# A state-space layer and a gated feed-forward in one kernel: x loaded by token halves, the dt work placed among the convolution steps, sums transposed between units, down weights scaled before they are split

## The chip, the cores and the metric

The kernel runs on one core of one Trainium2 chip. The metric is the device time of one execution in microseconds (us), lower is better; comparisons use the median of several runs.

## The reference

Input x has 4 sequences of 256 tokens with 512 features. The layer is x1 = layernorm(x + ssm(x)), out = layernorm(x1 + ffn(x1)). Cut to what matters:

```python
# ssm: HID 512, NH 128 heads of HD 64, DIN 8192, G 8 groups, N 128, chunk 32, conv of K 4 taps
zxbcdt = x @ in_proj_w.T                     # gate 8192 | xBC 8192 + 2*8*128 | dt 128
xBC = silu(causal_conv4(xBC) + conv_b)       # x, B, C
dt = softplus(dt + dt_bias);  A = -exp(A_log)
xs = x * dt;  cum = cumsum(A * dt)
# per head: y[i] = sum_{j<=i} (C_i . B_j) * exp(cum_i - cum_j) * xs[j] + D * x[i]
# (the reference does it by chunks of 32 and states carried between them)
y = y * silu(gate)
y = group_rmsnorm(y, 8 groups) * norm_w
return y @ out_proj_w.T
# ffn: I = 1376, integer weights with a scale per output row
g = x1 @ (gate_wq * gate_scale).T;  u = x1 @ (up_wq * up_scale).T
return (g * u) @ (down_wq * down_scale).T    # down_scale: one per output feature, 512
```

## The kernel before, in words

**Numbers in two parts.** Each fp32 product is made of three TensorE products. ScalarE (`act`) casts an operand to the matmul type (`x_hi`, `w_hi`), VectorE (`dve`) or GpSimd (`pool`) subtracts it from the original (`x_lo`, `w_lo`), and TensorE (`pe`) adds w_hi x_hi, w_hi x_lo and w_lo x_hi into one PSUM bank. A unit is the projection of 128 output features for 512 tokens (HALF): 4 chunks of features times 3 products, 12 matmuls (`project`, L1001).

**Order.** There is no planner: each engine has its own program written out by hand, and they meet in counting semaphores (`x.then_inc(s, 1)`, `wait_ge(s, n)`). Every DMA is issued by SyncE (`sp`) in one queue. The stages are:

1. *Start.* SP loads the dt weights, the transposed x in four chunks of 128 features by 1024 tokens (`x_raw`, which lies in the later tile `acc`), the first B/C weights, `dtp` (dt bias and A_log), the mask, the identity and the feed-forward scales. ScalarE casts chunk by chunk (L418), VectorE subtracts (L674), and TensorE projects dt for tokens 0 to 511 and then 512 to 1023 into the two halves of `ip` (L1028). ScalarE and VectorE read them (L433, L681) for softplus.
2. *Steps of B and C* (`conv_bc`, `step`, `bc_unit`). For s = 1 to 8 TensorE makes four units of group s's B and C weights; they go round the four banks of `ip` and `yp`. ScalarE applies the first tap (`tap0`, L441) and a tanh (L446), VectorE the other three taps (L691) and the SiLU (L697). From s = 2 on TensorE also makes the scores B.C of the group before (`group_scores`, L1042, L1044) into `df`, two units after it began the step; the first of them waits for the last SiLU of step s-1 (`silu_done`), which VectorE does after the first tap of step s. ScalarE copies the scores to `g_stage` (`stage_g`, L452), GpSimd multiplies them with the causal mask (`mask_g`, L334), and SP stores them. GpSimd also makes the low part of each step's weights (`split_lo`, L317). In the numbering of this text step s is the one in which TensorE makes the units of group s.
3. *dt.* softplus is log1p done with care for small arguments: VectorE makes t = (e + 1) - 1 (L723), adds 1 where t is zero to the logarithm and to t (L726, L728), takes 1/t in four pieces (L709), and GpSimd multiplies and adds (L351 to L355) and forms A dt (L357). In the kernel before the three passes stand between steps 2 and 3 on VectorE, and a reciprocal ahead of each of step 3's four units; the three GpSimd operations and the one after them stand ahead of the masks of group 1. The running sums come ahead of step 8 (L737).
4. *Step 9* makes the first x and gate units (only the two banks of `ip`: unit j waits until unit j-2 is read) and the scores of group 7. `dt_l` is transposed ahead of it into `tr` (L1067), the sums `dt_e` after it (L1084), then the first x block (`turn`, L1076). VectorE copies dt (L762), negates the sums (L777, `neg_cum_j`), and multiplies the turned x by dt (L757). `gate` (L750) frees the banks of `ip` for the main loop.
5. *Main loop*: 64 blocks of 128 features (`one`), and after each eight of them the norm and the output projection (`burst`, L1148). The diff doesn't touch it.
6. *Feed-forward.* For 11 blocks of 128 of the 1376 rows TensorE makes the gate and up units (`gate_up`); ScalarE copies the gate product out (`gate_out`), VectorE multiplies it with the up product (`times_up`). The down weights of each block are cast (`down_hi`, L607) and subtracted (`down_lo`, L922) on the way; blocks 8 to 10 (LATE = 8) lie in the space of x_hi and x_lo. Then `down` makes eight output tiles, each of three parts (4, 4 and 3 blocks, `h_split` and `h_rest`): 33 matmuls (L1205). VectorE multiplies each with `dsc`, the down scale spread to all partitions (L977), adds it to `acc` (L979), and normalizes (`moments`, `normalize`); GpSimd gives the inverse deviation and SP stores. `dsc` lies in the tile `sq` of the main loop and is loaded last.

The waits that the diff touches:

```python
pe.wait_ge(fh_done, 2 * FB + 1)       # before: all h products, ahead of the first down tile
dve.sem_inc(fo_free, 2)               # before: both banks given free only after that
sp.wait_ge(red_done, NG * TT + 1)     # the last sum of squares has read sq
```

Of the kernel before, what the change touches and what calls it, by code (L numbers as in the profile page):

```python
# [18 lines left out]
P = 128  # L19
# [30 lines left out]
def build(nc, hid_t, hid_n, dt_pack, bc_pack, in_pack, out_pack, gu_pack, down_pack, ffn_scale,  # L50
# [4 lines left out]
    with ExitStack() as ctx:  # L55
# [60 lines left out]
        x_in, c_in, acc_in, g_in = [sem(f"x_in{c}") for c in range(KC)], sem("c_in"), sem("acc_in"), sem("g_in")  # L116
# [27 lines left out]
        f_hi, f_lo, fd_hi, fd_lo = sem("f_hi"), sem("f_lo"), sem("fd_hi"), sem("fd_lo")  # L144
        fg_done, fu_done, fg_evac, fh_done = sem("fg_done"), sem("fu_done"), sem("fg_evac"), sem("fh_done")
        h_hi, h_lo, h_used, fo_done, fo_free, fo_step = (sem(n) for n in ("h_hi", "h_lo", "h_used", "fo_done", "fo_free", "fo_step"))
# [29 lines left out]
        def _(sp):  # L176
            sp.dma_start(w_raw[:, 0, 0:HID], dt_pack[:, 0:HID]).then_inc(raw_in[0], 16)
            for c in range(KC):
                sp.dma_start(x_raw[:, c, :], hid_t[:, c, :]).then_inc(x_in[c], 16)
            sp.dma_start(w_raw[:, 1, :], bc_pack[0]).then_inc(raw_in[1], 16)  # L180
            sp.dma_start(dtp[:, :], dt_pack[:, HID:HID + 2]).then_inc(c_in, 16)
# [21 lines left out]
            sp.wait_ge(x_lo_done, KC)  # L203
# [80 lines left out]
            load_gu(1, 1)  # L284
            load_down(0, 0)
# [22 lines left out]
        def _(pool):  # L308
# [37 lines left out]
            split_lo(3, 1, 1024, 10)  # L346
            mask_g(0, 0)
# [10 lines left out]
            with pool.Fori(2, 4) as pair:  # L358
                for par in range(2):
                    mask_g(pair * 2 + (par - 3), 1 - par)  # L360
                    split_lo(pair * 2 + (par + 1), 1 - par, 1024, 10)
# [49 lines left out]
        def _(act):  # L411
# [4 lines left out]
            for c in range(KC):  # L416
                act.wait_ge(x_in[c], 16)
                act.copy(r(x_hi[:, c, :]), x_raw[:, c, :]).then_inc(x_hi_done, 1)  # L418
# [10 lines left out]
            act.wait_ge(c_in, 16 * 4)  # L429
# [230 lines left out]
        def _(dve):  # L660
# [11 lines left out]
            for c in range(KC):  # L672
                dve.wait_ge(x_hi_done, c + 1)
                dve.tensor_tensor(r(x_lo[:, c, :]), x_raw[:, c, :], x_hi[:, c, :], ALU.subtract).then_inc(x_lo_done, 1)  # L674


            dve.wait_ge(c_in, 16 * 4)
# [24 lines left out]
            def conv_bc(s, par, first=False, reciprocals=False):  # L702

                for j in range(4):
                    if reciprocals:
                        if j == 0:
                            dve.wait_ge(dt_dve, 3)
                        o = dt_t[:, j * L:(j + 1) * L]
                        dve.reciprocal(o, o).then_inc(dt_dve, 1)  # L709
# [259 lines left out]
            for t in range(TT):  # L969
# [5 lines left out]
                if t == 0:  # L975
                    dve.wait_ge(dsc_in, 16)
# [291 lines left out]
```

## Time and profile before

| what | value |
|---|---|
| median of 3 runs | 1769.61 us (1769.25 to 1770.24) |
| the profiled execution, its own time | 1771.14 us |
| its span | 1769.3 us |
| TensorE busy | 1725.4 us, 98% of the span |
| VectorE, ScalarE, GpSimd busy | 1313.5, 992.0, 540.4 us |
| DMA | 159.6 MB, 90 GB/s over the span |

Busy time is the time in which an engine has an instruction in it. The matmuls are pipelined, so a busy TensorE is not one at its peak. The granted clock is TensorE's, 1.00 for the upper of its two levels (2.4 GHz) and 0.5 for the lower (1.2 GHz). The rows with a time in front give start and duration in us; in brackets stands how long the engine was idle before them and what ended it.

### The profile page before, as it was taken

The numbers are of one execution on the slowest core, as the hardware profiler recorded it, in microseconds if no ns is written. First come the engines' busy times: TensorE is split into PE (matmuls) and PEld (weight loads), VectorE is DVE, ScalarE is ACT, GpSimd is POOL, SyncE is SP. The second block draws the span as 40 slices with busy tenths as digits, with TensorE's granted clock in tenths as the row PEclk, the third lists the DMA queues.
The fourth block names the chain that finished last, engine by engine and source line by source line (L and its number), as shares of the span: only waits on it lengthen the run. The fifth ranks groups of instructions, "written<-read, shape, count | busy, mean of one in ns | idle before, by whom it ended". The sixth has DMA issues, their size and how long they took to land.

```text
span 1769.3 us, 33348 instructions
## 1 busy us (share of the span) xinstructions
PE 1725.4 (98%) x8672; PEld 1307.2 (74%) x8672; DVE 1313.5 (74%) x2040; ACT 992.0 (56%) x1985; POOL 540.4 (31%) x460
## 2 busy tenths in 40 slices
PE   7798999999999999999999999999999999899998
PEld 5687777777777777777777777777777777688876
DVE  5987788688868886888688868886888678873235
ACT  5355676467646764675477547654765476532221
POOL 2544443144313431343134313431343134210000
PEclk9999999999999999999999999999999999999999
DMA  4125444054405440544054405440543054202100
GB/s 155 60 90 160 128 117 118 13 129 119 113 13 130 120 110 13 131 123 107 13 133 121 107 13 133 120 107 16 131 121 106 18 130 112 72 34 66 43 24 36
DMA packets 175551, 159.58 MB, mean 90 GB/s; under 512 B 68896, under 2 KB 151072, under 8 KB 175392
## 3 DMA queue, kind: packets, MB, share of 16 engines
q1 hardware_dynamic: 175520, 159.22, 34.2%
q8 instruction: 13, 0.21, 0.0%
q14 instruction: 18, 0.15, 0.0%
HBM read 150.23 MB, written 8.91 MB: 90 GB/s over the span
## 4 chain that ended last, share of the span: by engine, by line
PE 83%; issue 4%; ACT 1%; DVE 1%; POOL 1%; ACTq 0%; POOLq 0%; DVEq 0%
PE ip L1001 46%; PE ip L1148 20%; PE yp L1098 10%; PE ip L1205 3%; PE tr L1076 3%; DVE red L841 1%; POOL work L381 1%; PE yp L1141 1%; ACT df L514 0%; ACT df L512 0%; DVE work L750 0%; ACT work L487 0%; ACT yt_hi L522 0%; ACT wo_hi L536 0%; PE tr L1122 0%
## 5 line engine op out<-in xcount | busy, mean ns | idle before, releaser
L1001 PE MATMUL ip<-x_hi,w_hi 128*128 128x512 f32 x1264 | 527.8, 418 | 3.3 <-DVE xc L691 1.7
L1001 PE MATMUL ip<-x_hi,w_lo 128*128 128x512 f32 x1264 | 502.5, 398 | 0.0
L1001 PE MATMUL ip<-x_lo,w_hi 128*128 128x512 f32 x1264 | 500.3, 396 | 0.0
L691 DVE SCALAR_TENSOR_TENSOR xc<-ip,prm,xc 128x510 f32<-128x510 f32 (+2 forms) x432 | 319.7, 740 | 166.9 <-ACT xc L441 165.7
L1001 PEld LDWEIGHTS ip<-x_hi,w_hi 128*128 128x128 f32 x1264 | 237.8, 188 | 91.5 <-issue 43.8
L1001 PEld LDWEIGHTS ip<-x_hi,w_lo 128*128 128x128 f32 x1264 | 238.7, 189 | 56.6
L788 DVE SCALAR_TENSOR_TENSOR m_sb<-df,g_sb 128x384 f32<-128x384 f32 x512 | 276.4, 550 | 5.2 <-ACT df L514 2.6
L1001 PEld LDWEIGHTS ip<-x_lo,w_hi 128*128 128x128 f32 x1264 | 239.8, 190 | 47.1
L441 ACT ACTIVATE xc<-ip,prm 128x512 f32<-128x512 f32 x144 | 111.9, 777 | 237.2 <-PE ip L1001 224.2
L512 ACT ACTIVATE df<-cum_i,neg_cum_j 128x256 f32<-128x256 f32 x512 | 239.2, 467 | 7.2 <-issue 5.5
L381 POOL TENSOR_TENSOR work<-work 128x512 f32 (+1 forms) x128 | 170.1, 1329 | 220.2 <-DVE work L795 219.4
L1098 PE MATMUL yp<-m_sb,xs 128*64 128x256 f32 (+1 forms) x2048 | 223.0, 339 | 5.3 <-DVE m_sb L788 5.3
L317 POOL TENSOR_TENSOR w_lo<-w_raw,w_hi 128x1024 fp32r<-128x1024 f32 x71 | 157.4, 2216 | 230.6 <-ACT w_hi L423 230.6
L1148 PE MATMUL ip<-wo_hi,yt_hi 128*128 128x512 f32 x512 | 206.9, 412 | 0.8 <-ACT yt_hi L522 0.8
L1098 PEld LDWEIGHTS yp<-m_sb,xs 128*64 128x64 f32 x2048 | 124.4, 136 | 110.0 <-issue 70.1
L522 ACT CAST yt_hi<-work 128x512 fp32r<-128x512 f32 x128 | 79.3, 620 | 222.2 <-PE ip L1148 207.3
L1148 PE MATMUL ip<-wo_hi,yt_lo 128*128 128x512 f32 x512 | 200.1, 399 | 0.0
L1148 PE MATMUL ip<-wo_lo,yt_hi 128*128 128x512 f32 x512 | 199.8, 398 | 0.0
L514 ACT ACTIVATE df<-cum_i,neg_cum_j 128x128 f32<-128x128 f32 x512 | 182.9, 357 | 0.0
L386 POOL TENSOR_TENSOR wo_lo<-wo_raw,wo_hi 128x512 f32 (+1 forms) x64 | 76.2, 1191 | 240.1 <-ACT wo_hi L536 240.1
L841 DVE TENSOR_REDUCE red<-sq 128x128 f32<-128x1024 f32 x64 | 127.3, 1989 | 11.7 <-ACT sq L560 11.5
L487 ACT ACTIVATE work<-ip 128x512 f32<-128x512 f32 x128 | 76.3, 597 | 104.3 <-PE ip L1001 98.4
(113 smaller groups left out, 2082.3 us busy)
## 6 DMA issues: line engine op xcount, KB each, us to landing
w_raw<-in_pack SPq DMA_DIRECT2D x64, 514.5 KB, 3.6
wo_raw<-out_pack SPq DMA_DIRECT2D x64, 257.0 KB, 3.6
cum_i<-cum_scratch SPq DMA_DIRECT2D x128, 128.0 KB, 2.4
cum_i<-cum_scratch SPq DMA_DIRECT2D x128, 112.0 KB, 2.4
cum_i<-cum_scratch SPq DMA_DIRECT2D x128, 96.0 KB, 2.2
cum_i<-cum_scratch SPq DMA_DIRECT2D x128, 80.0 KB, 2.2
cum_i<-cum_scratch SPq DMA_DIRECT2D x128, 64.0 KB, 2.3
g_scratch<-work SPq DMA_DIRECT2D x8, 768.0 KB, 3.7
```

The source lines that it names most:

```text
L317: pool.tensor_tensor(r(w_lo[:, par, 0:cols]), w_raw[:, par, 0:cols], w_hi[:, par, 0:cols], ALU.subtract).then_inc(w_lo_done, 1)
L381: pool.tensor_tensor(y_sb[:, bass.ds(kk, 1), o], x_act[:, par, o].unsqueeze(1), g_act[:, par, o].unsqueeze(1), ALU.mult).then_inc(y_mul, 1)
L441: act.activation(xc[:, buf, :], bank, ACT.Identity, bias=prm[:, par, col + 4:col + 5], scale=prm[:, par, col + 3:col + 4]).then_inc(tap0_d ...
L512: act.activation(df[:, u % 2, 0:L], cum_i[:, b // 2, h, b % 2, 0:L], ACT.Exp, bias=neg_cum_j[:, 2 * b, head])
L514: act.activation(df[:, u % 2, L:SC], cum_i[:, b // 2, h, b % 2, L:SC], ACT.Exp, bias=neg_cum_j[:, 2 * b + 1, head]).then_inc(exp_done, 1)
L522: act.copy(r(yt_hi[:, c % 2, :, :]), y_sb[:, b0:b0 + 4, t * P:(t + 1) * P]).then_inc(yhi_done, 1)
L691: dve.scalar_tensor_tensor(o[:, :, s:], i[:, :, :L - s], prm[:, par, col + 3 - s:col + 4 - s], o[:, :, s:], ALU.mult, ALU.add).then_inc(co ...
L788: dve.scalar_tensor_tensor(m_sb[:, u % 4, :], df[:, u % 2, 0:SC], 1.0, g_sb[:, b, :], ALU.min, ALU.mult).then_inc(m_done, 1)
L841: dve.tensor_reduce(red[:, :], sq[:, :, :].rearrange("p k t -> p t k"), AX.X, ALU.add).then_inc(red_done, 1)
L1001: last = pe.matmul(bank, r(w[:, par, at:at + P]), r(x[:, c, q * HALF:(q + 1) * HALF]), start=(n == 0), stop=(n == 3 * KC - 1))
L1098: last = pe.matmul(yp[h * HD:(h + 1) * HD, q, o + j * P:o + L], xs[:, par, 2 * b + j, h * HD:(h + 1) * HD], m_sb[:, (2 * b + h) % 4, cols] ...
L1148: last = pe.matmul(ip[:, t % 2, :], r(y[:, c % 2, i, :]), r(w[:, b0 + i, :]), start=(c % 2 == 0 and (i, n) == (0, 0)), stop=(c % 2 == 1 an ...
```

## The change

It has four parts.

1. x comes in eight transfers of 128 features by 512 tokens, the first tokens' four first, `dtp` between them with a semaphore of its own; casts, differences and matmul waits follow the halves.
2. The three dt passes stand behind the first three units of step 3, the reciprocals behind the second and fourth units of steps 4 and 5; GpSimd does its dt operations one by one after the splits of steps 6, 7 and 8 and ahead of the masks of group 5 (before, they stood in one piece after the split of step 4).
3. The sums are transposed in step 9 after its second unit. VectorE negates them right after the taps of the first unit; the gates come later, the first behind the first product with dt.
4. VectorE multiplies the integer down weights with the scale in place (`down_scaled`), before they are cast; the product of each output tile goes straight into `acc`. SP loads the scale ahead of the down weights. The first down tile waits for the last gate product to be copied out (`fg_evac`) and not for the last product h; its bank is free from the start.

```diff
-            for c in range(KC):
-                sp.dma_start(x_raw[:, c, :], hid_t[:, c, :]).then_inc(x_in[c], 16)
+            for q in range(2):
+                o = slice(q * HALF, (q + 1) * HALF)
+                for c in range(KC):
+                    sp.dma_start(x_raw[:, c, o], hid_t[:, c, o]).then_inc(x_in[c][q], 16)
+                if q == 0:
+                    sp.dma_start(dtp[:, :], dt_pack[:, HID:HID + 2]).then_inc(dtp_in, 16)
...
+            sp.wait_ge(red_done, NG * TT + 1)
+            sp.dma_start(dsc, down_scale.broadcast_to([P, HID])).then_inc(dsc_in, 16)
             load_down(0, 0)
...
             split_lo(4, 0, 1024, 10)
 
+            mask_g(1, 1)
+            split_lo(5, 1, 1024, 10)
+            mask_g(2, 0)
+            split_lo(6, 0, 1024, 10)
             pool.wait_ge(dt_dve, 7)
             pool.tensor_tensor(dt_l[:, :], dt_l[:, :], dt_t[:, :], ALU.mult).then_inc(dt_pool, 1)
+            mask_g(3, 1)
+            split_lo(7, 1, 1024, 10)
             pool.wait_ge(dt_pool, 1)
             pool.tensor_tensor(dt_l[:, :], dt_l[:, :], dt_e[:, :], ALU.mult).then_inc(dt_pool, 1)
+            mask_g(4, 0)
+            split_lo(8, 0, 1024, 10)
...
             def down_hi(n, par, dst):
-                act.wait_ge(fd_raw_in[par], (n - par) * 8 + 16)
-                act.copy(r(dst), wo_raw[:, par, 0:HID].bitcast(I32)).then_inc(fd_hi, 1)
+                act.wait_ge(fd_scaled, n + 1)
...
+                    if ones_at:
+                        dt_one(j)
+                    if j % 2 == 1 and reciprocals:
+                        reciprocal(reciprocals[j // 2])
...
-            conv_bc(3, 1, reciprocals=True)
-            with dve.Fori(2, 4) as pair:
+            conv_bc(3, 1, ones_at=True)
+            conv_bc(4, 0, reciprocals=(0, 1))
+            conv_bc(5, 1, reciprocals=(2, 3))
+            with dve.Fori(3, 4) as pair:
...
             x_tap(0, 0, 3, 0)
-            x_tap(0, 1, 1, 0)
-            x_silu(0, 0, 0)
-            x_tap(0, 1, 2, 0)
-            x_tap(0, 1, 3, 0)
-            x_silu(0, 1, 0)
-            gate(0, 0, 0)
-            gate(0, 1, 0)
             for q in range(2):
                 dve.wait_ge(tr_done, q + 3)
                 dve.tensor_scalar(neg_cum_j[:, 4 * q:4 * q + 4, :], tr[:, q, :].rearrange("p (t h) -> p t h", t=4),
                                   -1.0, None, ALU.mult).then_inc(tr_free, 1)
+            x_tap(0, 1, 1, 0)
+            x_tap(0, 1, 2, 0)
+            x_tap(0, 1, 3, 0)
+            x_silu(0, 0, 0)
+            x_silu(0, 1, 0)
+            x_times_dt(0, 0, 0)
+            gate(0, 0, 0)
             dve.wait_ge(tr_free, 4)
-            x_times_dt(0, 0, 0)
             x_times_dt(0, 1, 0)
+            gate(0, 1, 0)
...
+            def down_scaled(n, par):
+                dve.wait_ge(fd_raw_in[par], (n - par) * 8 + 16)
+                dve.tensor_tensor(wo_raw[:, par, 0:HID], wo_raw[:, par, 0:HID].bitcast(I32), dsc,
+                                  ALU.mult).then_inc(fd_scaled, 1)
+
...
             dve.wait_ge(fh_done, 2 * FB + 1)
-            dve.sem_inc(fo_free, 2)
+            dve.sem_inc(fo_free, 1)
             h_rest(0, 2, 0)
+            down_scaled(LATE + 2, 0)
             down_lo(LATE + 2, 0, *late_down(LATE + 2)[::-1])
...
-                dve.tensor_tensor(xc[:, 0, :], ip[:, t % 2, :], dsc, ALU.mult).then_inc(fo_free, 1)
-                dve.wait_ge(fo_free, t + 3)
-                dve.tensor_tensor(acc[:, t, :], acc[:, t, :], xc[:, 0, :], ALU.add).then_inc(fo_step, 1)
+                dve.tensor_tensor(acc[:, t, :], acc[:, t, :], ip[:, t % 2, :], ALU.add).then_inc(fo_free, 1)
...
-            step(NG - 1, 1, unit)
+            unit(NG + 1, 1, 0)
+            unit(NG + 1, 1, 1)
+            pe.wait_ge(dt_dve, 11)
+            for q in range(2):
+                pe.wait_ge(tr_free, q + 1)
+                for t in range(4):
+                    last = pe.transpose(tr[:, q, t * P:(t + 1) * P], dt_e[:, (4 * q + t) * P:(4 * q + t + 1) * P], ident[:, :])
+                last.then_inc(tr_done, 1)
+            group_scores(NG - 1, 1, 0)
+            unit(NG + 1, 1, 2)
...
             gate_up(FB - 1, 0)
-            pe.wait_ge(fh_done, 2 * FB + 1)
+            pe.wait_ge(fg_evac, 2 * FB + 1)
```

## Rows read from the trace of the kernel before

**Rows 1.** Busy time by engine on the page, us, share of the span and instructions.

```profile
PE 1725.4 (98%) x8672; PEld 1307.2 (74%) x8672; DVE 1313.5 (74%) x2040; ACT 992.0 (56%) x1985; POOL 540.4 (31%) x460
```

**Rows 2.** Stretches: length, busy us of PE, PEld, DVE, ACT, POOL; clock, DMA share, GB/s.

```profile
0.00:163.20 163.20, 138.79 (x608) 110.75 (x609) 129.16 (x167) 81.02 (x126) 73.22 (x64) 0.98 0.34 117
...
1575.00:1699.73 124.73, 124.73 (x536) 99.98 (x534) 38.29 (x51) 29.85 (x45) 0.55 (x1) 1.00 0.18 55
...
1701.06:1762.95 61.89, 61.89 (x264) 49.60 (x264) 34.27 (x65) 13.31 (x23) 3.83 (x7) 1.00 0.08 29
```

**Rows 3.** The timeline (start, duration), TensorE at its first matmul of the down product.

```profile
1701.06 0.48 PE L1205 MATMUL ip<-wo_hi,yt_hi 128*128 128x512 f32 x1 [1.34 <-DVEq L966]
```

**Rows 4.** The timeline, ScalarE's casts of x and of the first B/C weights.

```profile
8.76 1.04 ACT L418 CAST x_hi<-acc 128x1024 fp32r<-128x1024 f32 x1 [1.18 <-DMA acc<-hid_t]
...
11.30 1.05 ACT L418 CAST x_hi<-acc 128x1024 fp32r<-128x1024 f32 x1 [0.22 <-DMA acc<-hid_t]
...
12.63 1.05 ACT L426 CAST w_hi<-w_raw 128x1024 fp32r<-128x1024 f32 x1 [0.28 <-DMA w_raw<-bc_pack]
```

**Rows 5.** The timeline, TensorE and GpSimd around the first B/C unit.

```profile
12.40 0.80 PE L1028 MATMUL ip<-x_hi,w_hi 128*128 128x512 f32 x1 [0.48 <-ACT x_hi L418]
...
19.30 0.39 PE L1001 MATMUL ip<-x_hi,w_hi 128*128 128x512 f32 x1
...
13.75 2.00 POOL L343 TENSOR_TENSOR w_lo<-w_raw,w_hi 128x1024 fp32r<-128x1024 f32 x1 [8.33 <-ACT w_hi L426]
```

**Rows 6.** The timeline, ScalarE and VectorE near and after the last matmuls.

```profile
1704.61 0.62 ACT L607 CAST x_hi<-wo_raw 128x512 fp32r<-128x512 int32 x1
...
1762.99 0.69 DVE L977 TENSOR_TENSOR xc<-ip,sq 128x512 f32<-128x512 f32 x1 [1.50 <-PE ip L1205]
```

**Rows 7.** DMA issues of 1540 to 1600 us, KB each, median us to landing.

```profile
w_raw<-gu_pack SPq DMA_DIRECT2D x2, 512.0 KB, 3.7
...
wo_raw<-down_pack SPq DMA_DIRECT2D x3, 256.0 KB, 2.8
```

**Rows 8.** Three stretches of the opening, columns as in rows 2.

```profile
50.84:61.13 10.29, 4.27 (x12) 3.49 (x12) 10.21 (x10) 2.17 (x5) 5.90 (x4) 0.67 0.35 129
...
98.70:112.70 14.00, 14.00 (x67) 11.38 (x66) 11.42 (x17) 7.75 (x14) 7.01 (x6) 1.00 0.28 94
...
163.20:168.60 5.40, 5.40 (x21) 3.88 (x21) 1.56 (x3) 2.46 (x6) 0.00 (x0) 0.68 0.43 144
```

**Rows 9.** The timeline, VectorE at the dt work.

```profile
48.79 0.69 DVE L723 TENSOR_SCALAR work<-work 128x1024 f32<-128x1024 f32 x1
...
52.11 1.75 DVE L709 RECIPROCAL work<-work 128x256 f32<-128x256 f32 x1
...
53.78 0.65 DVE L691 SCALAR_TENSOR_TENSOR xc<-ip,prm,xc 128x510 f32<-128x510 f32 x1
...
54.34 2.38 DVE L697 SCALAR_TENSOR_TENSOR work<-work,xc 128x512 f32<-128x512 f32 x1
```

**Rows 10.** TensorE's waits from 30 to 165 us: total, times, longest.

```profile
PE df L1042 <- DVE work L697: 6.4, 2, 6.0
...
PE df L1042 <- ACT work L452: 2.4, 2, 2.0
...
PE tr L1076 <- DVE neg_cum_j L777: 2.2, 1, 2.2
...
PE ip L1001 <- DVE xc L691: 1.7, 1, 1.7
...
PE ip L1001 <- POOL w_lo L317: 1.4, 1, 1.4
```

**Rows 11.** The timeline, GpSimd's first dt product.

```profile
68.44 2.40 POOL L351 TENSOR_TENSOR work<-work 128x1024 f32<-128x1024 f32 x1 [11.61 <-DVE work L709]
```

**Rows 12.** The timeline, TensorE's transposes of the sums and of x.

```profile
158.47 1.04 PE L1084 MATMUL tr<-ident,work 128*128 128x128 f32 x8
...
161.71 1.22 PE L1076 MATMUL tr<-ident,work 128*128 128x128 f32 x8 [2.21 <-DVE neg_cum_j L777]
```

More of the change, by code:

```diff
@@ L113, in build @@
         SS = 448
-        x_in, c_in, acc_in, g_in = [sem(f"x_in{c}") for c in range(KC)], sem("c_in"), sem("acc_in"), sem("g_in")
+        x_in, c_in, acc_in, g_in = [[sem(f"x_in{c}_{q}") for q in range(2)] for c in range(KC)], sem("c_in"), sem("acc_in"), sem("g_in")
+        dtp_in = sem("dtp_in")
         raw_in = [sem("raw_in_even"), sem("raw_in_odd")]
@@ L357, in _ @@
             pool.tensor_scalar(dt_t[:, :], dt_l[:, :], rate[:, 0:1], -1.0, ALU.mult, ALU.mult).then_inc(dt_pool, 1)
[L358 to L361, printed above, removed]
             mask_g(5, 1)
@@ L415, in _ @@
             act.copy(r(w_hi[:, 0, 0:HID]), w_raw[:, 0, 0:HID]).then_inc(w_hi_done, 1)
-            for c in range(KC):
-                act.wait_ge(x_in[c], 16)
-                act.copy(r(x_hi[:, c, :]), x_raw[:, c, :]).then_inc(x_hi_done, 1)
+            for q in range(2):
+                o = slice(q * HALF, (q + 1) * HALF)
+                for c in range(KC):
+                    act.wait_ge(x_in[c][q], 16)
+                    act.copy(r(x_hi[:, c, o]), x_raw[:, c, o]).then_inc(x_hi_done, 1)
             def split_hi(s, par):
@@ L605, in down_hi @@
             def down_hi(n, par, dst):
-                act.wait_ge(fd_raw_in[par], (n - par) * 8 + 16)
-                act.copy(r(dst), wo_raw[:, par, 0:HID].bitcast(I32)).then_inc(fd_hi, 1)
+                act.wait_ge(fd_scaled, n + 1)
+                src = wo_raw[:, par, 0:HID]
+                if not isinstance(n, int):
+                    src = src.unsqueeze(1)
+                act.copy(r(dst), src).then_inc(fd_hi, 1)
             def gate_out(n, q):
@@ L671, in _ @@
                     dve.memset(cum_i[p:p + STAIR, :, :, :, o:o + p], MASKED).then_inc(stair_done, 1)
[L672 to L677, printed above, removed]
+            for q in range(2):
+                o = slice(q * HALF, (q + 1) * HALF)
+                for c in range(KC):
+                    dve.wait_ge(x_hi_done, q * KC + c + 1)
+                    dve.tensor_tensor(r(x_lo[:, c, o]), x_raw[:, c, o], x_hi[:, c, o], ALU.subtract).then_inc(x_lo_done, 1)
+            dve.wait_ge(dtp_in, 16)
             for q in range(2):
@@ L700, in last_silu, with dt_one, reciprocal, conv_bc @@
                 silu(s * 4 - 1, 1, bc_act(par)[:, 1, HALF:TOK])
-            def conv_bc(s, par, first=False, reciprocals=False):
-                for j in range(4):
[L705 to L709, printed above, removed]
+            def dt_one(j):
+                if j == 0:
+                    dve.wait_ge(dt_act, 4)
+                    dve.tensor_scalar(dt_t[:, :], dt_e[:, :], 1.0, 1.0, ALU.add, ALU.subtract).then_inc(dt_dve, 1)
+                elif j == 1:
+                    dve.wait_ge(dt_act, 5)
+                    dve.wait_ge(dt_dve, 1)
+                    dve.scalar_tensor_tensor(dt_l[:, :], dt_t[:, :], 0.0, dt_l[:, :], ALU.is_equal,
+                                             ALU.add).then_inc(dt_dve, 1)
+                elif j == 2:
+                    dve.wait_ge(dt_dve, 2)
+                    dve.scalar_tensor_tensor(dt_t[:, :], dt_t[:, :], 0.0, dt_t[:, :], ALU.is_equal,
+                                             ALU.add).then_inc(dt_dve, 1)
+            def reciprocal(j):
+                if j == 0:
+                    dve.wait_ge(dt_dve, 3)
+                o = dt_t[:, j * L:(j + 1) * L]
+                dve.reciprocal(o, o).then_inc(dt_dve, 1)
+            def conv_bc(s, par, first=False, ones_at=False, reciprocals=()):
+                for j in range(4):
                     tap(s * 4 + (j - 4), 1, bc_bank(j), j % 2, 5 * (j // 2), par)
@@ L943, in _ @@
                     gu_lo(n, par)
+                    down_scaled(n, par)
                     times_up(n - 1, 0)
@@ L1068, in _ @@
                 last.then_inc(tr_done, 1)
-            step(NG - 1, 1, unit)
+            unit(NG + 1, 1, 0)
+            unit(NG + 1, 1, 1)
+            pe.wait_ge(dt_dve, 11)
+            for q in range(2):
+                pe.wait_ge(tr_free, q + 1)
[4 more added lines that the diff above has]
+            unit(NG + 1, 1, 2)
+            group_scores(NG - 1, 1, 1)
+            unit(NG + 1, 1, 3)
+            group_scores(NG - 1, 1, 2)
+            group_scores(NG - 1, 1, 3)
             def turn(k, q, par):
@@ L1077, in turn @@
                                         ident[:, :])
-                last.then_inc(tr_done, 1)
-            pe.wait_ge(dt_dve, 11)
-            for q in range(2):
-                pe.wait_ge(tr_free, q + 1)
-                for t in range(4):
-                    last = pe.transpose(tr[:, q, t * P:(t + 1) * P], dt_e[:, (4 * q + t) * P:(4 * q + t + 1) * P], ident[:, :])
                 last.then_inc(tr_done, 1)
```

41 lines of the change are left out of this document (19 added, 22 removed).

## The prediction, made before the changed kernel was run

> **What bounds the kernel now.** I read the busy shares first, then the busy time by stages, then TensorE's waits in the stages that are not full, and last the timelines around those waits. TensorE is busy for 1725.4 us, VectorE for 1313.5 [rows 1]. By stages the opening (to 163.2 us) has TensorE busy 138.8 of 163.2 us, while the feed-forward's last product runs without a gap, 61.9 of 61.9 [rows 2]. What the change can give back is therefore TensorE's idle time and half-speed time in the opening, one wait ahead of the last product [rows 3], and what VectorE does after the last matmul. All else is TensorE's own work, and the diff leaves its matmuls as many as before.
>
> **x by token halves.** The dt projection of tokens 0 to 511 needs the x_hi of all four chunks. Whole chunks are cast at 8.76 (the second), 11.30 (the fourth) and take 1.04 us; TensorE starts on the fourth at 12.40 [rows 4, 5]. In the changed order the fourth half of these tokens has only four halves ahead of it and in it, as many bytes as the second whole chunk had: landed by 8.76. A cast of 128x512 takes 0.62 [rows 6], so TensorE could start on it at about 9.4, which is 3.0 us earlier. The tail of the dt projection follows, since the second halves land (in the old order of bytes) by 11.3, before the first tokens' matmuls end. The B/C units began at 19.30 and would begin at 16.3; their floor is the low part of the first B/C weights, 13.75 + 2.00 = 15.75 [rows 5], if the weights still land by 12.6 [rows 4]. Bounds: a transfer of half the size lands 0.9 us sooner (2.8 against 3.7) [rows 7], so halving the bytes doesn't halve the time. If each half took as long as a whole chunk, the start would gain nothing; the full gain is 3.0 to 3.5. The bytes are the nearer case, because the chunks follow one another at the pace of their bytes once they flow. I take 2.6.
>
> The Trainium skill ("DMA: Bandwidth & Descriptors", section Bandwidth) says to batch transfers to 1 MiB or more and, in its anatomy of one DMA, puts a fixed 2 us on each. By that the four added transfers would cost up to 8 us if the fixed part were serial. The two sizes above agree with such a constant (2.8 - 0.9 = 1.9), but the casts [rows 4] follow at 2.5 us for two chunks (8.76 to 11.30), so it overlaps here.
>
> **dt work spread over the steps.** Steps are the seven groups of B/C units that TensorE runs with the group scores; one lasts 14.00 us when nothing is in its way, and VectorE is busy 11.42 us of it, so it has 2.58 us to spare [rows 8]. Now three passes and four reciprocals stand in one piece: 48.79 to 52.11 for the passes, 1.67 us for a reciprocal [rows 9], 10.0 us in all. The scores of step 3 wait for the last SiLU of the unit before, which is queued behind them: 6.0 us, then 2.0 more for a chain through ScalarE. POOL sat waiting for the reciprocals and then gave dt and the masks first and w_lo late, 1.4 us [rows 10]. Together 9.4 us of idle. The stop also costs clock: in 50.84:61.13 the granted clock is 0.67, and the 4.27 us of matmul after the wait run at the lower level (1.2 instead of 2.4 GHz), worth 2.1 us [rows 8]. What stands in steps 3 to 5 beyond the pure work is 11.5 us.
>
> After the change the passes sit behind the taps of step 3, two reciprocals in step 4, two in step 5. The order of the SiLU ahead of the scores is kept, so no single wait is long. But 10.0 us of debt meets three slacks, 7.7 us: 2.3 us must show as waits of 0.5 to 1.3 us at the scores of steps 4, 5 and 6. A stretch by POOL comes on top: a SiLU of 0.68 took 2.38 while POOL subtracted [rows 9]. I add half of that stretch, 0.8: 3.1 us stay. Bounds: 1 us (the debt partly fades into the next steps) and 6 us (each step stretched once by 1.7 more). Gain 8.4.
>
> For the stretch the Trainium skill ("SBUF — State Buffer", section Who interferes with whom) says that a VectorE instruction with two SBUF inputs waits out a GpSimd instruction that reads SBUF, and that one with a single input doesn't. Two of the three passes have two inputs, the reciprocals one; by the rule the debt grows by some 0.7 us in place of my 0.8.
>
> POOL's queue moves too. The first dt product now stands behind the masks and split of step 6, waiting for the last reciprocal; the masks of group 3 and the split of step 7's weights are queued behind it, and behind the masks SP's store and its next weight load. The last reciprocal should end some 5 us into step 6; then 2.4 for the product [rows 11], four masks 4.4 (a mask is about 1.1), split 2.4 as the product: done 14.6 us in, where step 7 starts at 14.0 + about 1.3 of waits. It is hidden by 0.7 us; each us beyond that is a us of TensorE. SP's load of step 8 then leaves about 13 us into step 6 and lands 3.7 later [rows 7], ahead of its cast in step 7.
>
> **Turned sums between the last units.** Before, TensorE waited 1.7 us for taps, then ran the eight cumulative-sum transposes, then waited 2.2 us for their negation on VectorE [rows 10, 12]. Put between units, the eight transposes and the negation run while TensorE fills the taps' time: both waits go. What is late next is the gate of unit 0: turn, product with dt, gate, about 0.9 us of waiting before the first main unit (two VectorE operations of some 0.65 after the turn, less the second turn). Pipeline drains of three stops fall away with them, some 0.4 us by the timeline. The stretch 163.20:168.60 ran at a mean clock of 0.68 after the waits; 5.4 x 0.32 = 1.7 us come back if the clock stays at 2.4 GHz [rows 8]. Gain 1.7 + 2.2 + 0.3 (issue) - 0.9 + 0.4 + 1.7 = 5.4. Bounds: 3.7, the lower clock staying, to 6.5.
>
> **Down weights scaled ahead.** The added product (128x512, about 0.7 us) lies in VectorE's idle time of the feed-forward, where it is busy 38.3 of 124.7 us [rows 2]; without that cover it would cost 0.7 us for each of eleven blocks. The load of the scale moves in front of the first down weights, behind the last sum of squares; SP holds those and the third gate/up load until then, but the first down block is wanted 9 us later and a transfer lands within 4 [rows 7]: nothing.
> The first output tile no longer waits for the last product with `up`: the wait of 1.34 [rows 3] and a drain, 1.5 us. What is late next is its last part. The cast of the late block started at 1704.61 right behind its transfer [rows 6]; now the chain is cast of h, difference, scaling, cast, difference (0.5 + 0.6 + 0.7 + 0.6 + 0.7 = 3.1 us) after the first third, which ends about 2.8 us before TensorE wants the third part. With handoffs it comes 0.7 late. Net 0.8; bounds 0 and 1.5.
> Behind the last matmul one of six VectorE steps goes, 0.69 [rows 6]: 0.7.
>
> **Sum.** 2.6 + 8.4 + 5.4 + 0.8 + 0.7 = 17.9 us. The profiled execution took 1771.1 us: 1769.3 of span [rows 1] and 1.8 around it; it stands 1.5 above the median of 1769.6. From the profile 1753.2; from the median 1751.7, and I say 1751.5.
>
> **Rivals.**
> 1. VectorE's debt or POOL's queue costs more: the last reciprocal later, so that the split of step 7 comes after TensorE wants it, as the 1.4 us now [rows 10]. With 4 to 8 us more: 1755.5 to 1759.5. For it: the hidden margin is 0.7 us. Against: POOL's work between is the same as now.
> 2. The halves land no sooner: TensorE is at the dt projection as late as now, the gain of 2.6 is 0, or the B/C weights land late: 1754.1 to 1755. For it: 0.9 us only for half the bytes [rows 7].
> 3. More is got back: the debt fades and the full 3.5 us at the start: 1746 to 1748.
> 4. Slower, by VectorE and POOL in each other's way. The dt passes of POOL now lie in steps 6 to 8 beside their SiLUs. If each of the 24 SiLUs of steps 3 to 8 and the seven dt operations were stretched by 1.7 us as at 54.34 [rows 9], that is 53 us against 7.7 of slack not yet spent: 17.9 of gain turned into about 27 of loss, 1797. It decides from 0.94 us per operation. Against: in 98.70:112.70 POOL is busy 7.01 us and TensorE isn't stopped [rows 8].
> 5. The spreading does nothing: the waits only change their place and the clock falls at each; within 0.2%.
>
> **How the numbers follow.** Forecast 0.60, rival 1 0.18, rival 2 0.13, rival 3 0.05, rival 4 0.02, rival 5 0.02. The forecast's own range is 1748 to 1755. For 8 in 10 I keep the upper part of rival 1 and rivals 4 and 5 out and go to 1747 and 1758. About 0.2% (3.5 us) is what a measurement of this kernel can tell from no change. Faster is forecast and rivals 1 to 3: 0.95 with a little off for their tails; same 0.03, slower 0.02.
>
> **What would show it.** The first fourth-chunk matmul near 9.4 and the first B/C unit near 16.3; steps 3 to 6 of 14 to 15.3 us with waits of TensorE for VectorE under 1.5 us and no clock below 1.00; w_lo of step 7 before TensorE asks; one wait under 1 us ahead of the first main unit and full clock there; a wait of 0.7 us in the first output tile; five VectorE steps after the last matmul. It would be wrong if a weight split is late again, if the clock falls in spite of the short waits, or if the halves arrive at the old pace.

## The result, and the profile after

The changed kernel takes 1759.67 us (median of 6 runs, 1758.03 to 1760.87) against 1769.82 for the kernel before (6 runs): a ratio of 0.9942, 95% interval 0.9929 to 0.9955. It is faster by 10.2 us, where 17.9 were predicted, and 1759.67 lies above the range of 1747 to 1758. The profiled execution of the kernel after is its slowest one: 1760.87 us, with a span of 1759.1.

The page's first section, kernel after: busy us by engine, share of the span, instructions.

```profile
PE 1724.4 (98%) x8672; PEld 1304.5 (74%) x8672; DVE 1314.9 (75%) x2047; ACT 992.7 (56%) x1989; POOL 539.7 (31%) x460
```

Beside [rows 1] hardly a figure moves: the work is the same, and the 10.2 us are mostly idle time of TensorE taken out (its busy time fell by 1.0 us). Where it was taken out is read from the timeline of TensorE. First the start, kernel after, ScalarE, TensorE and GpSimd (beside [rows 4, 5]):

```profile
4.34 0.62 ACT L429 CAST x_hi<-acc 128x512 fp32r<-128x512 f32 x1 [0.28 <-DMA acc<-hid_t]
5.58 4.14 ACT L429 CAST x_hi<-acc 128x512 fp32r<-128x512 f32 x6 [0.62 <-DMA acc<-hid_t]
...
11.96 1.05 ACT L437 CAST w_hi<-w_raw 128x1024 fp32r<-128x1024 f32 x1 [0.72 <-DMA w_raw<-bc_pack]
...
6.25 2.12 PE L1067 MATMUL ip<-x_hi,w_hi 128*128 128x512 f32 x3 [0.44 <-ACT x_hi L429]
...
15.14 0.51 PE L1040 MATMUL ip<-x_hi,w_hi 128*128 128x512 f32 x1 [0.58 <-POOL w_lo L347]
...
13.08 2.00 POOL L347 TENSOR_TENSOR w_lo<-w_raw,w_hi 128x1024 fp32r<-128x1024 f32 x1 [7.67 <-ACT w_hi L437]
```

The first B/C unit begins at 15.14 instead of 19.30: 4.2 us sooner. The halves of x arrive so closely that six casts run as one row (5.58 to 9.72): their pace of 0.69 us is near the 0.62 that one cast takes, so here the cast and no longer the transfer sets it. The unit now waits 0.58 us for the floor that the prediction named, w_lo of the first B/C weights, which is itself sooner (13.08 instead of 13.75) because that transfer landed sooner as well.

Then the steps. One window over the six steps 3 to 8 (length, busy us of PE, PEld, DVE, ACT, POOL, clock, DMA share, GB/s), first of the kernel before, then of the kernel after.

```profile
44.98:142.05 97.07, 87.29 (x396) 70.65 (x394) 86.94 (x110) 47.59 (x80) 53.66 (x41) 0.96 0.26 89
```

```profile
40.92:138.38 97.46, 89.64 (x396) 72.36 (x394) 89.03 (x111) 47.96 (x80) 53.05 (x41) 0.95 0.28 97
```

The 8.4 us that the spreading was to bring are not there: in these two executions the steps last 0.4 us longer than before. The idle time fell by 2.0 us (9.78 to 7.82), but TensorE is busy 2.35 us more for the same 396 matmuls, at a lower clock. Its waits from 30 to 165 us (total, times, longest), beside [rows 10]:

```profile
PE df L1081 <- DVE work L714: 6.3, 2, 3.8
PE df L1081 <- ACT work L463: 1.8, 3, 1.2
PE ip L1040 <- DVE work L780: 0.9, 1, 0.9
```

One wait of 6.0 us in step 3 became one of 3.80 in step 6 and one of 2.53 in step 8, both for a SiLU (L714). The wait in step 8 had been 0.37. The timeline around the first of them, kernel after, TensorE and then VectorE and GpSimd:

```profile
94.37 1.21 PE L1081 MATMUL df<-work 128*128 128x256 f32 x2 [3.80 <-DVE work L714]
95.38 0.63 PE L1083 MATMUL df<-work 128*128 128x128 f32 x2
95.66 0.77 PE L1040 MATMUL yp<-x_hi,w_hi 128*128 128x512 f32 x1
...
100.43 0.40 PE L1040 MATMUL yp<-x_hi,w_lo 128*128 128x512 f32 x1
...
89.53 1.74 DVE L737 RECIPROCAL work<-work 128x256 f32<-128x256 f32 x1
91.18 0.65 DVE L708 SCALAR_TENSOR_TENSOR xc<-ip,prm,xc 128x510 f32<-128x510 f32 x1
91.75 2.49 DVE L714 SCALAR_TENSOR_TENSOR work<-work,xc 128x512 f32<-128x512 f32 x1
...
91.35 2.34 POOL L360 TENSOR_TENSOR work<-work 128x1024 f32<-128x1024 f32 x1 [10.17 <-DVE work L737]
```

The rows show a chain: the last reciprocal ends at 91.27 and releases GpSimd's first dt product at 91.35; that starts 0.4 us ahead of the very SiLU that TensorE's scores are waiting for; the SiLU takes 2.49 us instead of 0.68 and ends at 94.24; TensorE starts at 94.37. Then its clock: the unit that begins at 95.66 takes until 100.8, 5.2 us, where the next unit, at 2.4 GHz, takes 3.0 (101.23 to 104.27). The window over it reads 0.57:

```profile
93.00:101.00 8.00, 6.63 (x18) 5.38 (x19) 5.89 (x7) 1.91 (x4) 8.00 (x8) 0.57 0.22 84
```

Step 8, kernel after, VectorE and GpSimd:

```profile
116.33 2.71 DVE L714 SCALAR_TENSOR_TENSOR work<-work,xc 128x512 f32<-128x512 f32 x1
...
121.18 1.37 DVE L714 SCALAR_TENSOR_TENSOR work<-work,xc 128x512 f32<-128x512 f32 x1
...
123.89 2.43 DVE L767 TENSOR_TENSOR_SCAN work<-sq,work 128x256 f32<-128x256 f32 x4
126.24 0.72 DVE L708 SCALAR_TENSOR_TENSOR xc<-ip,prm,xc 128x510 f32<-128x510 f32 x1
126.88 0.78 DVE L714 SCALAR_TENSOR_TENSOR work<-work,xc 128x512 f32<-128x512 f32 x1
...
116.09 2.40 POOL L368 TENSOR_TENSOR work<-work 128x1024 f32<-128x1024 f32 x1
```

Here GpSimd's dt addition starts 0.24 us ahead of a SiLU of step 7 and stretches it to 2.71; the SiLU after it takes 1.37 beside a mask; the four cumulative sums stand behind, in one piece ahead of the critical tap (126.24) and SiLU, which ends at 127.66; TensorE's scores start at 127.72.

The Trainium skill ("SBUF — State Buffer", section Who interferes with whom) says that a VectorE instruction with two SBUF inputs contends with a GpSimd instruction that reads SBUF, because the second input comes through the read port that GpSimd uses, and that whoever holds the shared ports holds them exclusively. The trace agrees: both stretched SiLUs have two inputs in SBUF and end 0.55 us after the GpSimd operation (93.69 and 94.24; 118.49 and 119.04), as if they had begun when it ended.

The turned sums and the ends, kernel after: the window of the first main unit (beside [rows 12] and the 163.20 row of [rows 8]).

```profile
155.15:158.23 3.08, 3.08 (x14) 2.26 (x16) 2.07 (x4) 1.67 (x5) 0.08 (x1) 1.00 0.63 256
```

And the timeline, kernel after: the one wait of the last product (beside [rows 3]), and VectorE behind the last matmul (beside [rows 6]).

```profile
1697.05 0.47 PE L1251 MATMUL ip<-x_hi,yt_hi 128*128 128x512 f32 x1 [0.52 <-DVE x_lo L957]
...
1753.39 0.69 DVE L1018 TENSOR_TENSOR acc<-acc,ip 128x512 f32<-128x512 f32 x1 [1.50 <-PE ip L1251]
1754.12 0.69 DVE L909 BATCH_NORM_STATS2 stats<-acc 128x6 f32<-128x512 f32 x1
```

From the start of step 9 to the first main unit it was 21.15 us (142.05 to 163.20) and is 16.77: 4.4 less. The main loop's first unit takes 3.08 at full clock; before it took 4.60. The balance of the two traces is then 4.1 us at the start of step 3, -0.4 in the steps, 4.4 and 1.5 for the sums and the clock behind them, 1.4 in the last product and tail, and -0.8 in the main loop, where TensorE idles 13.2 us in place of 11.8, 0.8 of it in a new wait at a turn (L1128): 10.2 us.

### The profile page after: what moved, and what is told of

It reads as the page before. It is cut to its first block, busy times and chain, and to the rows that moved or that the text cites. A ratio compares the mean times of both kernels' runs of the same rounds, so it can differ in the third digit from the quotient of the medians.

```text
span 1759.1 us, 33301 instructions
## 1 busy us (share of the span) xinstructions
PE 1724.4 (98%) x8672; PEld 1304.5 (74%) x8672; DVE 1314.9 (75%) x2047; ACT 992.7 (56%) x1989; POOL 539.7 (31%) x460
## 4 chain that ended last, share of the span: by engine, by line
PE 85%; DVE 5%; issue 4%; ACT 2%; POOL 1%; DMA 0%; SPq 0%; ACTq 0%; POOLq 0%; DVEq 0%
PE ip L1040 48%; PE ip L1194 19%; PE yp L1144 10%; PE ip L1251 3%; PE tr L1128 3%; DVE xc L708 2%; PE yp L1040 1%; DVE work L714 1%; DVE red L871 1%; POOL work L390 1%; PE yp L1187 1%; PE df L1081 0%; DVE work L737 0%; DMA w_raw<-bc_pack 0%; ACT df L525 0%
## 5 line engine op out<-in xcount | busy, mean ns | idle before, releaser
L871 DVE TENSOR_REDUCE red<-sq 128x128 f32<-128x1024 f32 x64 | 127.5, 1993 | 11.7 <-ACT sq L571 11.5
```

What stands on the lines that cost most here:

```text
L871: dve.tensor_reduce(red[:, :], sq[:, :, :].rearrange("p k t -> p t k"), AX.X, ALU.add).then_inc(red_done, 1)
```

## The experiments

In what follows, debt is the time by which VectorE is behind because dt work was added to its steps, and the critical SiLU is the one that TensorE's scores of a step wait for. Two theories stood after the result. **Collision**: the last reciprocal and GpSimd's queue now fall so that dt operations of GpSimd start just ahead of a SiLU that TensorE needs; this makes about half of each long wait, and the clock falls behind it. **Debt alone**: 10 us of VectorE's work against 2.58 us of slack a step [rows 8] must show somewhere, whatever GpSimd does. A third, **phase**: the waits arise from the sooner start of the x halves, which moves one stream against another.

### Each part alone

The first four kernels are the kernel before with one part of the diff each. Their cores:

```
# x_halves_only
+for q in range(2):
+    for c in range(KC): sp.dma_start(x_raw[:, c, o], hid_t[:, c, o]).then_inc(x_in[c][q], 16)
# dt_spread_only
+conv_bc(3, 1, ones_at=True)
+conv_bc(4, 0, reciprocals=(0, 1))
+conv_bc(5, 1, reciprocals=(2, 3))      and GpSimd's products between its masks
# turned_sums_only
+unit(NG + 1, 1, 0)
+unit(NG + 1, 1, 1)
+pe.wait_ge(dt_dve, 11)                 then the eight transposes, then the other units
# down_scaled_only
+dve.tensor_tensor(wo_raw[:, par, 0:HID], wo_raw[:, par, 0:HID].bitcast(I32), dsc, ALU.mult)
```

> Only x by token halves, all else as before. The trace of the changed kernel has the first B/C unit 4.2 us earlier (15.14 against 19.30). If that gain stands by itself the time is 1765.5 to 1766, ratio 0.9975. If the steps after it give it back (the dt piece is then met in another phase), it is 1768 to 1769.5.

> Only the dt work spread over the steps. Theory A (collision: SiLUs that TensorE waits for are held back by GpSimd operations that start just ahead of them, two of the waits grow past 2 us and the clock falls behind each): the piece's 11.5 us of idle and half clock are given back by 11 us of new ones, ratio 0.998 to 1.001. Theory B, that of the prediction (debt only): ratio 0.995. Rival C (the spreading is good in itself and is spoilt only by starting 4 us earlier with the x halves): ratio 0.995 too, with waits under 1.5 us.

> Only the sums' transposes and their negation moved into step 9. The two traces differ by 6.0 us there (4.4 of idle, 1.6 of clock). If it stands alone: 1763.8, ratio 0.9966. If the clock falls anyway, 1765.5.

> Only the down weights scaled ahead of the split, and the first down tile free earlier. The traces differ by 1.4 us there: 1768.4, ratio 0.9992. If the added VectorE products cost something in the feed-forward it is 1770 or more.

Measured beside 1769.8 us of before (30 runs); the interval of down_scaled_only includes a ratio of 1, that is, no change:

```
kernel             median us (range, runs)             ratio    95% interval       gain us
x_halves_only      1767.32 (1765.99-1768.03, 11)       0.9986   0.9977 to 0.9995   2.5
dt_spread_only     1767.98 (1766.21-1770.13, 11)       0.9989   0.9980 to 0.9998   1.8
turned_sums_only   1764.82 (1763.78-1765.73, 8)        0.9970   0.9960 to 0.9981   5.0
down_scaled_only   1768.58 (1766.96-1769.37, 11)       0.9993   0.9984 to 1.0002   1.2
```

They add up to 10.5 us, against 10.2 for the whole. The spreading by itself brings 1.8 us, so it is the part that failed. Its waits of TensorE in steps 3 to 8:

```profile
PE df L1059 <- DVE work L701: 6.3, 2, 3.8
PE df L1059 <- ACT work L456: 1.8, 3, 1.2
```

They are the two rows of the kernel after, 3.80 and 2.53, without the x halves. That refutes the phase theory for the waits. The clock behind them is another matter. The six steps of dt_spread_only (length, busy us of TensorE, clock, DMA share, GB/s):

```profile
44.80:139.52 94.72, 86.91 (x396) 0.98 0.27 95
```

They last 94.72 us, 2.35 less than before and 2.7 less than in the changed kernel, with the same waits: after the wait of 2.53 the clock stays at 1.00 here and falls to 0.58 there. So of the 4.0 us that lower clock costs in the changed kernel's profiled execution, only 1.3 stand in this one.

The halves' gain in the first B/C unit is kept nearly whole in their trace up to the main loop, which begins 3.9 us sooner; 3.1 are left at the end of the trace, and the medians give 2.5. That difference stays open.

### The first product behind the critical SiLU

```
+            pool.wait_ge(silu_done, 22)
             pool.tensor_tensor(dt_l[:, :], dt_l[:, :], dt_t[:, :], ALU.mult).then_inc(dt_pool, 1)
```

> The changed kernel with one wait added: GpSimd starts the first dt product only when VectorE has done the last SiLU of step 5 (in the trace of the changed kernel the product starts at 91.35, 0.4 us before that SiLU, which takes 2.49 in place of 0.68). Collision theory: the SiLU takes 0.7, TensorE's wait at step 6 falls from 3.8 to 2.0 us, and less half-clock time follows; the wait of 2.5 at step 8 stays; 1755.5 to 1757.5. Debt theory: the SiLU is late because the reciprocals stand ahead of it; the wait stays 3.8 and the time 1759.7.

Measured: 1756.84 us (1755.52 to 1757.91, 4 runs), ratio 0.9926 [0.9910, 0.9941] to 1770.35 for the kernel before. The interval overlaps that of the changed kernel, but all four runs lie below all six of it (1758.03 and up). The timeline, VectorE and GpSimd:

```profile
92.14 0.68 DVE L715 SCALAR_TENSOR_TENSOR work<-work,xc 128x512 f32<-128x512 f32 x1
...
92.97 2.39 POOL L361 TENSOR_TENSOR work<-work 128x1024 f32<-128x1024 f32 x1 [11.40 <-DVE work L715]
```

The SiLU takes 0.68 us, the wait of step 6 is 1.99 instead of 3.80, and no clock below 1.00 is left in the steps. GpSimd's queue is 1.6 us later for it, and the w_lo of step 7 now comes 0.8 us after TensorE asks. So in step 6 collision makes 1.8 of the 3.8 us, debt 2.0; the 2.53 of step 8 stays. The six steps, columns as in [rows 2]:

```profile
41.33:133.77 92.44, 85.64 (x395) 69.16 (x394) 87.33 (x111) 48.17 (x80) 53.00 (x41) 1.00 0.28 98
```

That is 5.0 us less than the 97.46 of the changed kernel, of which only 1.0 is idle time (1.8 less for the SiLU, 0.8 more for w_lo) and 4.0 is clock. The medians differ by 2.8. How much of that clock the gate earned is not shown: behind the same wait of 2.53 in step 8, which the gate doesn't touch, this kernel keeps 1.00 as well.

### One suspected cost taken away

Two kernels cut operations down; each leaves part of dt uncomputed. In small_products GpSimd's two products and the addition that ends dt cover 8 of 1024 columns; in small_reciprocals VectorE's four reciprocals cover 8 of 256 columns.

```
-pool.tensor_tensor(dt_l[:, :], dt_l[:, :], dt_t[:, :], ALU.mult)
+pool.tensor_tensor(dt_l[:, 0:8], dt_l[:, 0:8], dt_t[:, 0:8], ALU.mult)      and two more
```

```
-o = dt_t[:, j * L:(j + 1) * L]
+o = dt_t[:, j * L:j * L + 8]
```

> The changed kernel with GpSimd's three dt products cut from 1024 columns to 8 (the rest of dt is left out). Collision theory: the waits at step 6 and step 8 fall to 2.0 and 0.4 us, the clock stays up, 1754 to 1755.5. Debt theory: 3.8 stays at step 6.

> The changed kernel with each reciprocal cut from 256 columns to 8 (the rest is left out), 6.7 us of VectorE time gone. Collision theory in its strong form: VectorE has the time anyway, GpSimd's first product still meets some SiLU, so a wait of 1 to 2 us stays at step 6. Debt theory: no wait at steps 5 and 6. Both leave the 2.5 us at step 8, where the sums and a stretched SiLU meet.

Measured: 1753.20 us (2 runs) and 1753.26 us (2 runs), both with ratio 0.9904 [0.9886, 0.9922]. With small products TensorE waits 2.62 us in step 6 and 0.38 in step 8. The step 8 number is as expected. The step 6 number is not (2.0 was): GpSimd's masks move up into the gap and catch the same SiLU, which takes 1.30:

```profile
92.06 1.30 DVE L714 SCALAR_TENSOR_TENSOR work<-work,xc 128x512 f32<-128x512 f32 x1
...
91.82 3.38 POOL L338 TENSOR_TENSOR work<-work,mask 128x384 f32<-128x384 f32 x3
```

With small reciprocals there is no wait at all in steps 5 and 6 (the 1.16 in step 4, behind the passes, stays), and step 8 keeps 2.49. GpSimd's first product still meets a SiLU there (89.23), which takes 1.15, and no wait follows: VectorE has the slack for it. So in step 6 debt is needed for a wait to appear, and the collision then adds to it; neither theory alone gives both kernels.

### Spread further, and every dt operation of GpSimd behind a SiLU

```
+conv_bc(2, 0, after=((1, dt_one, 0), (3, dt_one, 1)))
+conv_bc(3, 1, after=((1, dt_one, 2), (3, reciprocal, 0)))
+conv_bc(4, 0, after=((1, reciprocal, 1), (3, reciprocal, 2)))
+conv_bc(5, 1, after=((1, reciprocal, 3),))
+conv_bc(8, 0, after=((0, sums, 0), (0, sums, 1), (1, sums, 2), (1, sums, 3)))
+pool.wait_ge(silu_done, 21)            and 25, 26, 29 ahead of the other three
```

GpSimd's masks of three groups are also split in halves around the dt operations, and the addition moves ahead of the split of step 8's weights.

> A version meant to be better: the dt passes one step earlier, the reciprocals over steps 3 to 5 (1, 2, 1), the sums behind the first two units of step 8, and each GpSimd dt operation started by the end of a SiLU, so that the next SiLU is over 2.4 us away. If debt and collision together are the cause, no wait of TensorE above 0.6 us in steps 3 to 8, full clock there, steps 3 to 8 in 86 us in place of 97.5: 1748 to 1750. If GpSimd's ordinary masks and splits collide as often once the SiLUs shift, it stays above 1754.

Measured: 1755.85 us (1755.66 to 1756.78, 5 runs), ratio 0.9919 [0.9906, 0.9933]. That misses 1748 to 1750. The clock is full in all steps, but waits of 1.82, 2.60, 0.63 and 1.08 us stand in steps 3 to 6 and one of 1.36 ahead of step 9. The SiLU directly ahead of the wait of 1.82 takes 0.68, so no collision there lengthens it. Ahead of the 2.60 stand two SiLUs that meet GpSimd's ordinary splits and masks:

```profile
51.05 2.60 DVE L721 SCALAR_TENSOR_TENSOR work<-work,xc 128x512 f32<-128x512 f32 x1
...
64.15 1.46 DVE L721 SCALAR_TENSOR_TENSOR work<-work,xc 128x512 f32<-128x512 f32 x1
```

Gating the dt operations alone does not end the collisions: a SiLU moved by a microsecond meets the next operation of GpSimd.

### Both gates, then the sums, then the places of the pieces

Three kernels, each with one more edit than the one before it, on top of first_product_gated.

```
# both_gated
+            pool.wait_ge(silu_done, 28)
             pool.tensor_tensor(dt_l[:, :], dt_l[:, :], dt_relu[:, :], ALU.add).then_inc(dt_ready, 1)
# gated_sums_spread
+            conv_bc(8, 0, after=((0, sums, 0), (1, sums, 1), (1, sums, 2), (2, sums, 3)))
# early_pieces
+            conv_bc(2, 0, after=((1, dt_one, 0),))
+            conv_bc(3, 1, after=((0, dt_one, 1), (1, dt_one, 2)))
+            conv_bc(4, 0, after=((0, reciprocal, 0), (2, reciprocal, 1)))
+            conv_bc(5, 1, after=((0, reciprocal, 2), (2, reciprocal, 3)))
```

> The changed kernel with the first dt product behind the SiLU that step 6 waits for (as in first_product_gated) and, besides, GpSimd's dt addition behind the third SiLU of step 7, so that it no longer starts 0.25 us ahead of that SiLU. If collisions make the wait at step 8: that SiLU takes 0.7 to 0.8 instead of 2.71 us, the wait of 2.53 at step 8 falls to about 0.5 and the kernel comes to about 1754.8. If the four cumulative sums (2.43 us in one piece ahead of the critical first tap and SiLU) make it: the wait stays near 2.5 and the time near 1756.8.

> The one above, and the four cumulative sums stand behind units 0, 1 and 2 of VectorE's step 8 instead of in one piece ahead of it, so that the critical SiLU has none of them in front. If the sums are a cost of their own: no wait at all at step 8, and 0.5 us less than the kernel with both gates (2 to 2.5 less, if there the wait stayed). If they lie in slack anyway: the same time as that one, or a wait that only moves to the units of step 9.

> The one above, and no piece of dt work stands behind the last unit of a step any more, which is directly ahead of the tap and SiLU that TensorE's scores wait for: passes behind units 1 of step 2 and 0 and 1 of step 3, reciprocals behind units 0 and 2 of steps 4 and 5. If the place of a piece counts: the waits at steps 4 to 6 (0.42, 1.16, 0.25, 1.99 in first_product_gated) come to 1.0 to 1.5 in all and the time to 1751.5 to 1752.5. If only the sum of VectorE's work counts (10.0 us against 2.58 of slack a step): the waits keep a sum of 3 to 4 us and the time stays within 0.5 us of the kernel above.

```
kernel              median us (range, runs)          ratio    95% interval       waits in steps 4, 5, 6, 8
both_gated          1755.07 (1754.35-1755.74, 5)     0.9916   0.9902 to 0.9929   1.17 0.26 1.99 1.65
gated_sums_spread   1753.95 (1753.74-1754.02, 4)     0.9909   0.9894 to 0.9924   1.15 0.25 2.00 none
early_pieces        1754.44 (1754.01-1754.64, 5)     0.9912   0.9899 to 0.9926   see below
```

The addition's gate works as such: the SiLU of 2.71 us takes 0.68 again. But the wait of step 8 goes only from 2.53 to 1.65. The rest is not the sums by themselves. In small_products they stand in one piece too, and the wait is 0.38; in the kernel before it was 0.37. The timeline of both_gated, VectorE and GpSimd, and then of small_products, TensorE:

```profile
117.34 1.53 DVE L716 SCALAR_TENSOR_TENSOR work<-work,xc 128x512 f32<-128x512 f32 x1
...
120.22 2.78 DVE L769 TENSOR_TENSOR_SCAN work<-sq,work 128x256 f32<-128x256 f32 x4
...
117.20 1.13 POOL L372 TENSOR_SCALAR work<-work,rate 128x1024 f32<-128x1024 f32 x1
118.30 2.42 POOL L338 TENSOR_TENSOR work<-work,mask 128x384 f32<-128x384 f32 x2
```

```profile
121.96 0.70 PE L1081 MATMUL df<-work 128*128 128x256 f32 x2 [0.38 <-DVE work L714]
```

The gate moves GpSimd's next operations onto the next SiLU, which takes 1.53 where small_products has 0.71, and onto the sums, 2.78 where it has 2.43; with 0.1 at the critical SiLU that is the 1.27 between 1.65 and 0.38. By this comparison some 0.4 of the 2.53 us in step 8 stand without any stretch, as before the change, and some 2.15 are collision. Spreading the sums gives the late SiLUs room, and the wait goes, though the SiLU of 1.53 is still there. Neither expectation for both_gated had this.

The third edit does not help. No wait is longer than 1.4 us any more, but between 30 and 165 us there are six at the scores in place of four, 5.3 us in all in place of 3.8:

```profile
PE df L1084 <- ACT work L465: 5.3, 6, 1.4
PE ip L1043 <- DVE work L783: 0.9, 1, 0.9
PE ip L1043 <- POOL w_lo L321: 0.3, 1, 0.3
```

In the profiled executions its clock is full. The steps of these two kernels, gated_sums_spread and early_pieces:

```profile
41.23:131.74 90.51, 87.00 (x395) 70.27 (x394) 85.25 (x109) 47.64 (x80) 54.00 (x41) 0.98 0.27 96
```

```profile
40.93:131.82 90.89, 85.67 (x395) 69.14 (x394) 86.67 (x109) 47.86 (x80) 54.50 (x41) 1.00 0.27 96
```

3.51 us of idle and 1.3 us of lower clock in the one (87.00 less 85.67), 5.22 and none in the other: 4.8 and 5.2. Where a piece stands decides which waits there are; their price is nearly the same in these two. That it is so because the work is the same is argued, not shown. gated_sums_spread has the lowest median of the kernels that compute all of the reference: 15.7 us below the kernel before, measured beside it at 1769.65, and 5.7 below the changed kernel, with intervals that don't overlap. From early_pieces it can't be told apart.

## Why the prediction was wrong

Its terms, against what the traces and the parts show:

- **x by token halves, 2.6.** The trace shows 4.2 at the first B/C unit, above the full gain of 3.5 that was thought the most. The price of a half was put too high: the weight load for the fourth half is at 7.57 where 9.4 was said, since six casts follow one another at 0.7 us, and the B/C weights landed sooner too. The forecast moment of the unit, 16.3, was 15.14, and the floor was the one named. By medians the part brings 2.5; that this is near 2.6 is luck, as the term was off in the trace. The fixed 2 us per transfer that the prediction takes from the Trainium skill ("DMA: Bandwidth & Descriptors") is given there, in the section Anatomy of one DMA — SWDGE (gpsimd) path, for transfers that GpSimd issues; SyncE issues these, and six halves are cast within 4.14 us.
- **dt work spread over the steps, 8.4.** This is the step that failed. It said that of 11.5 us over the pure work 3.1 would stay: 2.3 of debt and half a stretch, 0.8. What stands there is 97.46 less 85.64 of full-clock matmul time (the busy time of first_product_gated's steps, all at 2.4 GHz), 11.8 us: 7.8 of idle and 4.0 of lower clock. As terms: debt 1.2, 0.25 and 2.0 in steps 4 to 6, 0.4 in step 8 as before, collision 1.8 in step 6 and 2.15 in step 8, clock 4.0. The debt in steps 4 to 6 is 3.4 where 2.3 was said. The larger misses are two. The stretch was counted half and once, 0.8, and measured 4.0: it strikes the critical SiLU of step 6, where it counts whole, and SiLUs ahead of step 8. And the clock was taken to stay at 2.4 GHz because waits would be under 1.5 us, a loss of 0, where waits of 3.80 and 2.53 came and the profiled execution loses 4.0 (1.3 in that of dt_spread_only, with the same waits; by medians the spreading brings 1.8 of the 8.4). With the sums spread and both gates (gated_sums_spread), 4.8 us stay.
- **That no wait is long because the order of the SiLU is kept.** The order was kept, and a wait of 3.8 us came all the same. The lateness adds up over steps 4 to 6 until the last reciprocal, and just that reciprocal releases GpSimd: the moment at which GpSimd begins is tied to the moment at which VectorE is latest. The prediction had the dt operations of GpSimd and the SiLUs in its rows, but asked of the passes only whether they have two inputs in SBUF; the SiLU has two as well.
- **POOL's queue, hidden by 0.7.** The split was in time, though not as reckoned: the last reciprocal ended 6.6 us into step 6 (91.27, the step begins at 84.71) where 5 was said. The split of step 7 ran from 98.40 to 100.40, 4.9 us before TensorE's step 7 at 105.34, since the long wait had moved that too. It shows only where the wait is gone: 0.8 us in first_product_gated.
- **Turned sums, 5.4.** Near: 4.4 us of idle time and 1.5 of clock in the trace, 5.0 by medians; one wait of 0.94 ahead of the first main unit (0.9 was said) at full clock.
- **Down weights and tail, 0.8 + 0.7.** The traces agree, 1.4: the wait of 1.34 went and one of 0.52 came in its place in the third part (0.7 was said); one VectorE step of 0.69 less at the end. The part alone gives 1.2, which by its interval can't be told from nothing.
- Not foreseen: 1.3 us more idle time in the main loop, with one wait of 0.8 for VectorE at a turn (L1128) that before had not. Its cause was not looked for.

Of the rivals, the result lies just above the upper end of rival 1 (1755.5 to 1759.5), which has the debt as its cause but named the late split of step 7 as its place, and that split was in time. Rival 4's mechanism, dt operations of GpSimd beside the SiLUs of steps 6 to 8, is the one that was at work. It was sized at 1.7 us for each of 31 operations and so discarded; in truth a few that strike where VectorE has no slack left are enough, and the rest vanish in slack. Rival 5 said that the waits only change their place and the clock falls at each: for the six steps alone that is what the two profiled executions show, 97.07 against 97.46.

## What to carry to other kernels

Work spread over steps still has to fit into their slack; sum the slack up to the point where the last piece releases something on another engine, and look at what that release starts at the moment of greatest lateness. Where GpSimd and VectorE both read SBUF, try to gate GpSimd's optional operations behind VectorE's critical instruction, and look at what the gate moves them onto: here one added wait took 1.8 us off a wait and gave 2.8 by medians, clock included, while the second gate hit the next SiLU. A stretch of 1.81 us of a SiLU without slack behind it cost 1.8, one where VectorE had slack cost nothing (small_reciprocals), so a mean over all operations tells little.

## What the runs showed of the hardware

- A SiLU of 0.68 us took 2.49 and 2.71 when a GpSimd operation of 2.34 and 2.40 us had begun 0.40 and 0.24 us before. Masks did it too (1.30), and splits of weights (2.60 beside one of 2.39).
- The clock after a wait is not a function of the wait's length alone. In step 8, after the same wait of 2.53, it stayed at 1.00 in first_product_gated and dt_spread_only and was 0.58 over the next 4 us in the changed kernel. After 1.99 to 2.00 us in step 6 it stayed at 2.4 GHz in first_product_gated and fell to 1.2 GHz for some 3.4 us in both_gated and gated_sums_spread, at the same place with the same instructions; after 2.62 us it stayed in small_products. The windows from 92.80, first_product_gated and then gated_sums_spread (length, busy us and count of PE, clock, DMA share, GB/s):

```profile
92.80:96.80 4.00, 3.85 (x18) 1.00 0.00 0
```

```profile
92.80:96.80 4.00, 3.95 (x11) 0.57 0.00 0
```

- Halves of x of 256 KB, eight one behind the other, are cast at a pace of 0.7 us each (5.58 to 9.72, six), near the 0.62 of one cast, where whole chunks of 512 KB had come at 1.3 [rows 4].
